# The last group of a state-space mixer: its turn written out, its y tiles handled one by one, its output weight in the input weights' buffers

### Which function is being tuned?

```python
proj = hidden @ in_proj_w.T                   # gate, x | B | C, dt
xBC  = silu(causal_conv4(x | B | C))
state = state * exp(dt * A) + dt * x (outer) B ;  y = state . C + x * D
var  = mean(y * y) over the group's 512 channels
yn   = y * rsqrt(var + eps) * norm_weight * silu(gate)
out += yn @ out_proj_w[group].T               # summed over the 8 groups
```

### What was edited?

The last group's output weight is loaded into the first four input-tile buffers (`end`), as soon as input tiles 0 to 3 of the last turn have been projected, and GpSimd splits it there in its last turn. The last turn of ScalarE and VectorE is written out after their loops, with other work between its y tiles: as soon as y tile k is squared, VectorE gates it, ScalarE rounds it and VectorE forms its rest. TensorE projects the tiles one by one as before, but waits on the new semaphores, and sums the squares ahead of the last tile, not ahead of the first.

```diff
@@ mixer_groups
+        end, end_hi, end_rest = (t[:, 0:CT].rearrange("p j k n -> p j (k n)") for t in (s.win, s.win_hi, s.win_rest))
@@ sync
-            sp.wait_ge(out_ready, (G1 - 1) * TT)
-            load_wout(sp, G1 - 1)
+            sp.wait_ge(x_ready, (G1 - 1) * NX + CT)
+            sp.dma_start(end.rearrange("p j n -> p (j n)"), tables["wout"][G1 - 1]).then_inc(ld_end, 16)
@@ tensor, project_last_out
-                pe.wait_ge(s.wout_split, (g + 1) * CT)
+                pe.wait_ge(end_split, CT)
                 pe.wait_ge(s.x_summed, (g + 1) * TT)
                 pe.wait_ge(gate_done, (g + 1) * CT)
                 for k in range(CT):
-                    pe.wait_ge(y_split, g * CT + k + 1)
+                    if k == CT - 1:
+                        sum_squares(g)
+                    pe.wait_ge(y_end_split, k + 1)
                     for i in range(TT):
                         at = slice(i * P, (i + 1) * P)
-                        last = split_products(pe, ps[:, i], [(y_hi[:, k, at], y_rest[:, k, at], s.wout_hi[:, k],
-                                                              s.wout_rest[:, k])], start=k == 0, stop=k == CT - 1)
+                        last = split_products(pe, ps[:, i], [(y_hi[:, k, at], y_rest[:, k, at], end_hi[:, k],
+                                                              end_rest[:, k])], start=k == 0, stop=k == CT - 1)
@@ tensor, after the loop
-            sum_squares(G1 - 1)
             project_last_out(G1 - 1)
@@ gpsimd, turn
-                if not first:
+                if last:
+                    pool.wait_ge(ld_end, 16)
+                    for k in range(CT):
+                        split(pool, m, end[:, k], end_hi[:, k], end_rest[:, k], end_cut, end_split, k)
+                elif not first:
@@ scalar
+            def square(g, k):
+                act.wait_ge(y_added, g * CT + k + 1)
+                if k >= 2:
+                    act.wait_ge(sum_step, g * (CT - 1) + k - 1)
+                act.activation(ysq[:, k % 2], y[:, k], ACT.Square).then_inc(sq_done, 1)
@@ scalar, end of turn(g, first, last=False)
                 for k in range(CT):
-                    act.wait_ge(y_added, g * CT + k + 1)
-                    if k >= 2:
-                        act.wait_ge(sum_step, g * (CT - 1) + 1)
-                    act.activation(ysq[:, k % 2], y[:, k], ACT.Square).then_inc(sq_done, 1)
+                    square(g, k)
+                    if last and k > 0:
+                        round_y(g, k - 1)
+                if last:
+                    round_y(g, CT - 1)
                 act.preload_act_table_set(EXP_LN)
@@ scalar, after turn 0
-            with act.Fori(1, G1) as g:
+            with act.Fori(1, G1 - 1) as g:
                 turn(g, False)
+            turn(G1 - 1, False, True)
             rsqrt(G1 - 1)
-            for k in range(CT):
-                round_y(G1 - 1, k)
@@ vector
-            def rest_of_y(g, k):
+            def rest_of_last_y(g, k):
                 dve.wait_ge(y_cut, g * CT + k + 1)
-                dve.tensor_tensor(y_rest[:, k], y[:, k], y_hi[:, k].bitcast(F32), ALU.subtract).then_inc(y_split, 1)
+                dve.tensor_tensor(y_rest[:, k], y[:, k], y_hi[:, k].bitcast(F32), ALU.subtract).then_inc(y_end_split, 1)
+            def gate_squared_y(g, k):
+                dve.wait_ge(sq_done, g * CT + k + 1)
+                gate_y(g, k)
@@ vector, end of turn(g, first, last=False), after y tile k is added
                     if k >= 2:
                         add_squares(g, k - 1)
+                    if last and k >= 2:
+                        rest_of_last_y(g, k - 2)
+                    if last and k > 0:
+                        gate_squared_y(g, k - 1)
                 add_squares(g, CT - 1)
+                if last:
+                    rest_of_last_y(g, CT - 2)
+                    gate_squared_y(g, CT - 1)
+                    rest_of_last_y(g, CT - 1)
@@ vector, after turn 0
-            with dve.Fori(1, G1) as g:
+            with dve.Fori(1, G1 - 1) as g:
                 turn(g, False)
-            for k in range(CT):
-                gate_y(G1 - 1, k)
-                if k > 0:
-                    rest_of_y(G1 - 1, k - 1)
-            rest_of_y(G1 - 1, CT - 1)
+            turn(G1 - 1, False, True)
```

More of the change, by code:

```diff
@@ L864, in mixer_groups @@
         gated, out_ready = sem("gated"), sem("out_ready")
-        y_cut, y_split, sum_step = sem("y_cut"), sem("y_split"), sem("sum_step")
+        y_cut, y_split, sum_step, y_end_split = sem("y_cut"), sem("y_split"), sem("sum_step"), sem("y_end_split")
+        ld_end, end_cut, end_split = sem("ld_end"), sem("end_cut"), sem("end_split")
+        end, end_hi, end_rest = (t[:, 0:CT].rearrange("p j k n -> p j (k n)") for t in (s.win, s.win_hi, s.win_rest))
         block = c.enter_context(nc.Block())
@@ L1066, in tap0, with turn @@
                                bias=s.convb[:, bass.ds(g, 1), j], scale=s.convw[:, bass.ds(g, 1), j, KC - 1]).then_inc(tap0_done, 1)
-            def turn(g, first):
+            def square(g, k):
[3 more added lines that the diff above has]
+                act.activation(ysq[:, k % 2], y[:, k], ACT.Square).then_inc(sq_done, 1)
+            def turn(g, first, last=False):
                 def exps(hh):
```

### What does the profiler show before the change?

The page is one execution under the profiler, slowest core; times in us unless marked ns, Lnnn a source line. Parts: engine busy times, 40 slices in busy tenths (PEclk is TensorE's granted clock), DMA queues, the critical chain, the costliest instruction groups (busy, mean ns, idle before and its releaser), DMA issues. The chain is left out here.

```text
span 1343.6 us, 20256 instructions
## 1 busy us (share of the span) xinstructions
PE 1191.8 (89%) x6224; PEld 900.0 (67%) x6224; DVE 840.6 (63%) x1465; ACT 688.5 (51%) x1450; POOL 783.5 (58%) x638
## 2 busy tenths in 40 slices
PE   7898785879999999999946999999999999999834
PEld 4676343657777777777735777777777777777623
DVE  2466464666866877778566646464646465656586
ACT  0476121455537347265314857575757575757432
POOL 1690047537769678694137848484858585756150
PEclk9699897899999999999977999999999999999956
DMA  9100000212222112120006001010101010200010
GB/s 355 54 2 2 1 1 0 78 31 64 71 70 70 62 55 86 62 70 31 31 18 214 19 32 48 24 54 23 55 19 59 16 62 16 62 0 31 0 36 31
DMA packets 29335, 67.79 MB, mean 50 GB/s; under 512 B 4656, under 2 KB 6384, under 8 KB 26736
## 3 DMA queue, kind: packets, MB, share of 16 engines
q1 hardware_dynamic: 27856, 64.51, 14.8%
q10 hardware_dynamic: 1440, 2.79, 0.6%
HBM read 66.04 MB, written 1.25 MB: 50 GB/s over the span
## 5 line engine op out<-in xcount | busy, mean ns | idle before, releaser
L76 PE MATMUL ps<-xT_hi,mx_win_hi 128*128 128x512 f32 x320 | 136.8, 428 | 4.7 <-DVE mx_xc L1159 4.7
L1159 DVE SCALAR_TENSOR_TENSOR mx_xc<-ps,mx_convw,mx_xc 128x510 f32<-128x510 f32 x144 | 107.1, 745 | 35.6 <-ACT mx_xc L1065 22.9
L77 PE MATMUL ps<-xT_rest,mx_win_hi 128*128 128x512 f32 x320 | 127.1, 397 | 0.0
L78 PE MATMUL ps<-xT_hi,mx_win_rest 128*128 128x512 f32 x320 | 127.1, 397 | 0.0
L1647 DVE CUSTOM_DVE_ANT_0 xa_neg<-ps,xa_nmask 128x512 f32<-128x512 f32 x128 | 88.3, 690 | 58.9 <-PE ps L78 56.4
L91 POOL TENSOR_TENSOR mx_win_hi<-mx_win,zero 128x512 fp32r<-128x512 f32 x80 | 91.3, 1142 | 57.5 <-DMA mx_win<-in_win 57.4
L93 POOL TENSOR_TENSOR mx_win_rest<-mx_win,mx_win_hi 128x512 fp32r<-128x512 f32 x80 | 117.0, 1463 | 6.3
L1563 ACT ACTIVATE xa_prob<-xa_neg,xa_nmax 128x512 f32<-128x512 f32 x128 | 92.6, 723 | 53.1 <-DVE xa_nmax L1647 52.7
L1630 DVE TENSOR_TENSOR xa_neg_rest<-xa_neg,xa_sq_hi 128x512 fp32r<-128x512 f32 x48 | 51.1, 1065 | 82.6 <-ACT xa_sq_hi L1548 82.6
L1660 DVE TENSOR_TENSOR xa_probT_rest<-ps,xa_probT_hi 128x512 fp32r<-128x512 f32 x128 | 87.5, 684 | 15.4 <-ACT xa_probT_hi L1573 14.9
L91 POOL TENSOR_TENSOR mx_wout_hi<-mx_wout,zero 128x512 fp32r<-128x512 f32 x32 | 40.6, 1268 | 84.4 <-DMA mx_wout<-in_wout 84.4
(11 more groups left out here) (287 smaller groups left out, 3443.7 us busy)
## 6 DMA issues: line engine op xcount, KB each, us to landing
mx_win<-in_win SPq DMA_DIRECT2D x80, 256.0 KB, 2.6
xa_win<-in_xwin SPq DMA_DIRECT2D x48, 256.0 KB, 2.6
mx_wout<-in_wout SPq DMA_DIRECT2D x8, 1024.0 KB, 4.8
xa_wout<-in_xwout SPq DMA_DIRECT2D x8, 1024.0 KB, 4.7
ctx<-in_ctx SPq DMA_DIRECT2D x1, 2048.0 KB, 13.9
xa_ctxT<-in_ctxT SPq DMA_DIRECT2D x2, 1024.0 KB, 8.2
wqkv<-in_wqkv ACTq DMA_DIRECT2D x4, 384.0 KB, 7.4
xT<-in_xT SPq DMA_DIRECT2D x4, 256.0 KB, 7.4
```

The costliest lines, as they stand in the source:

```text
L76: pe.matmul(out, a_hi, b_hi, start=start and n == 0, stop=False)
L77: pe.matmul(out, a_hi, b_lo, start=False, stop=False)
L78: last = pe.matmul(out, a_lo, b_hi, start=False, stop=stop and n == len(terms) - 1)
L1159: dve.scalar_tensor_tensor(out=acc[:, :, n:], in0=src[:, :, 0:S - n], scalar=s.convw[:, bass.ds(g, 1), j, KC - 1 - n], in1=acc[:, :, n:], ...
```

### How fast was the old version?

| | before |
|---|---|
| median of 3 runs | 1343.78 us |
| profiled execution, its time / its span | 1345.4 / 1343.6 us |
| TensorE busy | 1191.8 us (89%) |
| VectorE busy | 840.6 us (63%) |
| ScalarE busy | 688.5 us (51%) |
| GpSimd busy | 783.5 us (58%) |
| mean granted TensorE clock | 0.945 |

### Did it help?

The edit saved 0.9% of the run time.

The changed kernel took 1330.93 us (median of 4 runs, 1328.76 to 1331.20) against 1342.40 us (4 runs, 1340.38 to 1344.49): ratio 0.991, 95% interval 0.9889 to 0.9932, about 12 us faster. Forecast were 1332.0 us, in a range of 1328.5 to 1336.5.

A forecast was written before the change was run, and what follows sets the result against it. The prediction took a serial tail to bound the stretch, its output products waiting for GpSimd's weight split. Products ending 12.6 us earlier, less 0.6 us for the early split, gave 1332.0 us, range 1328.5 to 1336.5.

The forecast's parts named there:

- Products start when the first rest of y is there: Last group's tail: first y rest near 672, then 48 products at 0.23 us, ending near 684.3 instead of 696.9.
- the forecast 1: TensorE in the tail: the sum of squares placed before the last tile adds about 1 us.
- VectorE, alone, takes about 0.75 us a step: VectorE in the tail: 15 steps at about 0.75 us from 667.15, without GpSimd's split beside them, end near 679.
- Should the clock be low for the first 12 products, 2.5 us come back: TensorE's first 12 output products: a low clock, as before the change, would cost 2.5 us of the gain.
- 0.6 us off for the split beside the last turn's decay products: Last turn: GpSimd's early split, now running beside the decay products, takes 0.6 us off the gain.
- The written-out turns might stall on new code, and the early split hold up the transposes: Written-out ACT and DVE turns, VectorE before the transposes: together over 16 us lost, for 1348 us; chance of slower 0.03.
- The net forecast: Whole kernel: products end 12.6 us earlier, less 0.6 us for the early split, predicting 1332.0 us.

### Why was the prediction right?

**The main cause.** Before, the last group's 48 output products could not start until GpSimd had split an output weight whose buffer came free only at the end of the turn: TensorE idled for 7.3 us on it, and the split slowed the VectorE operations that make the products' other input. With the weight loaded early and split in GpSimd's idle time, the tail (from the first y matmul of the last group to the last statistics of x) went from 35.0 to 22.2 us, and the kernel from 1342.4 to 1330.9 us. Runs with parts of the change give the steps:

| kernel | tail, us | step |
|---|---|---|
| before | 35.0 | |
| written-out turn and tile order only, weight split in the old place | 34.9 | 0.1 |
| whole change, the old split still running beside, nothing waiting for it | 26.8 | 8.2 |
| whole change | 22.2 | 4.5 |

So 8.2 us come from not waiting, 4.5 us from leaving VectorE alone, and next to nothing from the order tile by tile, as long as the weight is late. About 1.6 of the 8.2 us are TensorE's clock: with the late weight the first 8 products ran at half clock, 3.52 us against 1.95. The whole times of the four rows agree with the larger steps and leave the first open: medians of 1341.95, 1343.08, 1333.44 and 1330.93 us (the last from the first set of runs, where the kernel before had 1342.40).

With the weight early the order does count: the early weight alone, in the old order, made the tail 28.3 us (kernel 1337.99 us, ratio 0.9956), so the order is worth the other 6.1 us. Of these, 4.6 us are an earlier start of the products (6.3 us behind the first y matmul, not 10.9) and 2.4 us the clock, which was low for the first 12 products in the old order; the sum of squares, now between the products, takes 0.8 us back. Neither half explains the gain without the other.

**Point by point.**

- *Products start when the first rest of y is there, about 6.5 us after the first y matmul, and end about 18.8 us after it.* Measured: 6.3 and 18.7 us, the sum of squares between them at 0.8 us for the forecast 1.
- *VectorE, alone, takes about 0.75 us a step.* Each gating took 0.75 us and each rest 0.69. The prediction built this into its sum without giving it a price; it is 4.5 us. The Trainium skill, "SBUF — State Buffer", section "Who interferes with whom", states that a VectorE instruction with two SBUF inputs contends with a GpSimd instruction that reads SBUF, and that one with at most one SBUF input, outside the 2-port modes, does not. The trace agrees: with the old split put back beside the change, the gating (two inputs in SBUF) took 1.77 us, the y tile (one input in PSUM) 0.73.
- *Should the clock be low for the first 12 products, 2.5 us come back.* It was not: the granted clock stayed at 1.00 (2.4 GHz) from the first y matmul to the last product, where before it was 0.50 (1.2 GHz) for the first 12 products. The forecast took all 48 products at full clock, and so counted this gain without naming it. Matmuls that only filled the gap of the kernel before brought 2.3 us of the tail back. The Trainium skill, "TensorE: Matmul & The Clock Gate", section "What's actually happening", has a clock that halves when TensorE has been idle and comes back when it has been busy; in the kernel before the granted clock did both, 0.50 through the gap and 1.00 behind the first 12 products.
- *0.6 us off for the split beside the last turn's decay products.* Measured nothing. Two decay products took 2.92 us and not 1.82, but VectorE then waited 2.06 us for TensorE where it had waited 3.06. From the loading of ScalarE's SiLU table in that turn to the first y matmul it is 23.60 us, 23.57 before. Without this term the forecast would have been 1331.4 us.
- *The written-out turns might stall on new code, and the early split hold up the transposes.* Neither shows. From the SiLU table load of the turn before to the last group's first y matmul, a stretch that holds the step from the loop into the written-out turn, it is 77.19 us, 77.59 before; and the kernel with the written-out turn and the old split had a tail as before and took 1343.08 us, ratio 1.001 (1.0 to 1.0019).

The net forecast was 12 us, the timed gain is about 12 us (9 to 15 by the interval). The mechanism was right in every term but the 0.6 us; that the time came within 1.1 us is in part luck, as the kernel before alone ranges over 4.1 us. The two profiled executions differ by 14.3 us; of what is over the tail's 12.8, 0.4 lies in the stretch ahead of the tail just named, and the rest outside the change, within the spread of runs.

What stays open: whether the 1.1 us by which the kernel with the tile order alone was slower (medians; ratio 1.001, from 1.0) is real, as its tail does not show it; and why the clock was low for 8 products there and for 12 in the kernel before.

### What carries over to other kernels?

At the end of a loop, look for buffers that are kept for a next iteration that does not come: the last weight can go where dead inputs lie, and its preparation into idle time. Reordering the work behind a wait brings nothing while the wait stands (0.1 us here) and nearly as much as the early weight itself once the wait is gone (6.1 and 6.7 us); test the two apart and together. When moving work of one engine off the path, price also what it did to its neighbour (4.5 us) and to the clock of the engine that waited (2.3 us).

### What did the runs show of the hardware?

- VectorE and GpSimd take turns where a VectorE operation has two SBUF operands. Beside the split most such operations took 1.5 to 1.8 us (0.68 to 0.75 alone), and GpSimd's steps 1.5 to 1.6 us (1.04 to 1.29 in the changed kernel). With the old split put back beside the change, all eight ended 0.54 to 0.56 us after the GpSimd instruction beside which they had started, so the price goes by how much of that instruction is left: 1.77 us for a gating that started 1.21 us before its end, 0.87 us for a sum that started 0.31 us before it.
- In the kernel with the early weight alone, the granted clock fell when TensorE had been idle for 2.5 us, busy for about 1 and idle again for 1.9, and the first 12 products then ran at 0.50. With the old split beside the change it stayed at 1.00, with gaps of 1.7, 1.7 and 1.5 us ahead of the first three runs of 12 products.
- The time at half clock behind a gap was not always the same: 12 products in the kernel before, 8 in the kernel with the tile order alone, whose gap was the longest (12.1 us).
- Matmuls added in the gap did not keep the clock up, but took the low stretch on themselves: 0.50 from 677.0 to 679.0 us of the span, 1.00 from 679.5, and all 48 products behind them at 1.00.
